# Row maxima of two PSUM banks in one VectorE instruction

**Profile.** The page is one execution under the profiler, slowest core; times in us unless marked ns, Lnnn a source line. Parts: engine busy times, 40 slices in busy tenths (PEclk is TensorE's granted clock), DMA queues, the critical chain, the costliest instruction groups (busy, mean ns, idle before and its releaser), DMA issues. The chain is left out here.

```text
span 1727.4 us, 23300 instructions
## 1 busy us (share of the span) xinstructions
PE 1512.5 (88%) x6235; PEld 860.5 (50%) x6235; DVE 1310.7 (76%) x1908; ACT 869.8 (50%) x1531; POOL 607.4 (35%) x486
## 2 busy tenths in 40 slices
PE   3669999999999799999999999966888989889896
PEld 2422222222222387787787877843454544455554
DVE  5766777777777667767777677676899899899986
ACT  3536666666666666666666666641233232332331
POOL 7221111111111133333333333324465465565554
PEclk7769999999999999999999999986888788888887
DMA  2522101110110301011010110000000000000000
GB/s 75 127 52 38 38 14 26 37 37 12 27 37 1 133 5 68 0 67 66 1 68 14 53 67 1 0 19 0 1 1 7 1 7 6 0 6 7 1 7 13
DMA packets 39157, 49.23 MB, mean 28 GB/s; under 512 B 8237, under 2 KB 34991, under 8 KB 37296
## 3 DMA queue, kind: packets, MB, share of 16 engines
q1 hardware_dynamic: 37792, 48.12, 9.9%
q10 hardware_dynamic: 1296, 0.34, 0.1%
HBM read 39.52 MB, written 8.52 MB: 28 GB/s over the span
## 5 line engine op out<-in xcount | busy, mean ns | idle before, releaser
L661 DVE TENSOR_REDUCE mx_a<-ps 128x1 f32<-128x512 f32 x512 | 326.7, 684 | 130.0 <-PE ps L771 126.8
L599 ACT ACTIVATE PR_a<-ps 128x512 f32<-128x512 f32 x512 | 283.4, 600 | 97.4 <-PE ps L791 88.4
L1022 DVE SCALAR_TENSOR_TENSOR h_e<-ps,bias,act_a_e 128x512 f32<-128x512 f32 x256 | 192.0, 750 | 145.5 <-PE ps L1056 97.8
L1490 PE MATMUL ps<-prod,ident 128*128 128x256 f32 x512 | 246.6, 650 | 9.8 <-DVE sc L1343 6.4
L771 PE MATMUL ps<-KS,QZ 96*128 96x512 bf16 x512 | 204.8, 401 | 26.0 <-DMA iota_a<-in_iota 12.0
L954 POOL TENSOR_TENSOR y_w_e<-y_e,weB_e 128x512 f32<-128x512 f32 x64 | 83.0, 1297 | 375.2 <-ACT y_e L981 375.2
L791 PE MATMUL ps<-QZ,KS 99*128 99x512 bf16 x512 | 194.5, 385 | 21.1 <-ACT PR_a L599 20.5
L1054 PE MATMUL ps<-xf_hi,w_hi_e 128*128 (+1 forms) x512 | 203.4, 397 | 9.7 <-DVE h_e L1022 5.2
L1055 PE MATMUL ps<-xf_lo,w_hi_e 128*128 (+1 forms) x512 | 204.0, 398 | 0.0
L1056 PE MATMUL ps<-xf_hi,w_lo_e 128*128 (+1 forms) x512 | 203.3, 397 | 0.0
L1043 DVE TENSOR_TENSOR h_lo_e<-h_e,h_hi_e 128x512 fp32r<-128x512 f32 x256 | 199.1, 778 | 0.0
(11 more groups left out here) (206 smaller groups left out, 2449.1 us busy)
## 6 DMA issues: line engine op xcount, KB each, us to landing
weB_e<-wscr SPq DMA_DIRECT2D x8, 2048.0 KB, 9.5
QZ<-qscr SPq DMA_DIRECT2D x96, 64.0 KB
qscr<-part_p SPq DMA_DIRECT2D x16, 192.0 KB, 2.7
kscr<-part_p SPq DMA_DIRECT2D x16, 192.0 KB, 2.7
KS<-kscr SPq DMA_DIRECT2D x16, 192.0 KB
x_tok<-in_x SPq DMA_DIRECT2D x8, 256.0 KB, 6.1
KS<-kscr SPq DMA_DIRECT2D x16, 128.0 KB
out<-oS SPq DMA_DIRECT2D x8, 256.0 KB, 2.3
```

The source lines that it names most:

```text
L599: nc.scalar.activation(PR[:, u % 2, j, :], ps[:, pos % 3, :], ACT.Exp, scale=scale).then_inc(s_pr, 1)
L661: nc.vector.reduce_max(mx[:, g % 2, col:col + 1], ps[:, SM + i % 2, :], AX.X).then_inc(s_mxr, 1)
L1022: nc.vector.scalar_tensor_tensor(h32[:, ft % 2, :], ps[:, B_BANK + ft % 2, :], bias[:, ep, FT + ft:FT + ft + 1], act_a[:, ft % 2, :], ALU. ...
L1490: last = nc.tensor.matmul(ps[:, SC, 0:HH], ident[:, :], terms[:, d, :], start=d == 0, stop=d == D - 1)
```

**Old kernel.**

| | before |
|---|---|
| median of three runs | 1734.56 us (1729.85 to 1736.33) |
| profiled execution, its span | 1727.4 us |
| TensorE matmul busy | 1512.5 us (88%) |
| VectorE busy | 1310.7 us (76%) |
| ScalarE busy | 869.8 us (50%) |
| one-bank reductions (VectorE) | 512, 326.7 us busy |
| maximum products (TensorE) | 512, 204.8 us busy |
| mean granted TensorE clock | 0.909 |

**Reference program.**

```python
xn = _layernorm(x, axis=-1)
q = (xn @ Wq.T + bq).reshape(b, n, H, HD)      # b = 8, n = 512, H = 16, HD = 8
k = (xn @ Wk.T + bk).reshape(b, n, H, HD)
v = (xn @ Wv.T + bv).reshape(b, n, H, HD)
score = jnp.einsum('bihd,bjhd->bhij', q, k)
attn = jax.nn.softmax(score / SQRT_D, axis=-1)
o = jnp.einsum('bhij,bjhd->bihd', attn, v).reshape(b, n, f)
x = x + o @ Wo.T + bo + _L0_ffn_ref(xn, ...)   # mixture of 8 experts, then layer 1 in the same manner
```

**Change tried.** VectorE skips the even positions. At an odd position it waits for that position's product and reduces both banks in one instruction over 128 x 2 x 512 elements, which writes two columns of `mx` four apart. The instruction adds 2 to `s_mxr`, so TensorE sees both banks released at once. TensorE's instructions, their order and the constants that they wait for are unchanged.

```diff
                             for i in which:
+                                if i % 2 == 0:
+                                    continue
                                 n = x * 16 + (4 * u + i)
-                                col = (u // 2) * 8 + (i % 2) * 4 + 2 * (u % 2) + i // 2
+                                col = (u // 2) * 8 + 2 * (u % 2) + i // 2
                                 dve.wait_ge(s_mxp, n + 1)
-                                nc.vector.reduce_max(mx[:, g % 2, col:col + 1], ps[:, SM + i % 2, :], AX.X).then_inc(s_mxr, 1)
+                                nc.vector.tensor_reduce(mx[:, g % 2, col:col + 5:4], ps[:, SM:SM + 2, :], AX.X, ALU.max).then_inc(s_mxr, 2)
```

**Predicted.** The exchange of two score banks between TensorE and VectorE was taken as the bound; 240 us over 120 steps plus 16 us gave 1990 us at full clock, 2280 at half; forecast between, 2130 us, range 1970 to 2270.

**After the run.** Run time went up by 24.0%.

The changed kernel takes 2149.09 us (median of four runs, 2147.04 to 2151.51) against 1732.56 us before: a ratio of 1.2395, 95% interval 1.237 to 1.2419. The profiled execution has a span of 2146.6 us, 419.2 us more than the 1727.4 us of before.

A forecast was written before the change was run, and what follows sets the result against it.

The forecast's parts named there:

- The saving on VectorE: First attention, VectorE: the change removes 256 instructions; VectorE was busy 71.5%, neither engine full, so the exchange bounds the stage.
- The step at full clock: First attention loop: pairs of 2.2 and 3.4 us make a step 5.6 us instead of 3.57; 120 steps add 240 us.
- The two-bank reduction: VectorE, first attention: one reduction over both banks put at 1.22 us, against 2 x 0.683 for two.
- The wait ahead of the value products: Second pair of a loop step, which has the value products between its halves: some 0.2 us of wait.
- the restart: First attention, after each two-bank reduction: about 0.1 us to restart, an estimate.
- VectorE's start: First attention: 0.43 us from the second product of a pair to the start of its reduction.
- Its price for the lost overlap: First attention at full clock: 240 us over 120 loop steps and 16 us for the eight steps ahead.
- The step at half clock: First attention loop at clock 0.50: some 2.4 us of each step come twice, 8.0 us a step, 2280 us in all.
- The eight steps ahead of the loop: First attention, before its loop: about 2 us more for each step, 16 us.
- The way to end not slower: First attention: scores and value products fill TensorE during each reduction, giving 1697 us; program order stands against it.
- the term of 0.15 us saved per pair: First attention, VectorE: 256 x 0.15 us saved would alone remain if TensorE were filled during each reduction, giving 1697 us.
- The rival that the instruction itself is slow: Set up for a follow-up, no chance given: the two-bank instruction is slow; two one-bank ones would give 1730 to 1780 us.

**Why the prediction was right.**

It forecast 2130 us (1970 to 2270) and a slower kernel; measured were 2149.09 us. A step below is four positions of the first attention: four maximum products and their reductions, in two pairs of banks.

**The cause.** The first attention of the kernel is an exchange of two PSUM banks between TensorE and VectorE. One instruction for both banks makes VectorE wait until both are filled and TensorE wait until both are reduced, and TensorE, in program order, has one score product to do meanwhile. The two engines now work in turn. With 1280 repeated products added, most of them in TensorE's waits, the granted clock of the loop stood at 1.00 and the stretch from the first to the last reduction took 721.3 us, against 456.9 before and 871.8 after the change. So the lost overlap costs 264 us, and the other 150 are the lower clock, a mean of 0.67 between 250 and 350 us. (The whole kernel with the added products took 2010.72 us, 138 less than the changed one, as some of them, in steps without a wait, cost 12 us.)

**The saving on VectorE was put aside, rightly.** Before, these reductions kept VectorE busy 71.5% of the stage, and it was not the bound. Its reductions went from 326.7 to 313.7 us of busy time, 13 us, while its idle time before them went from 130.0 to 556.0 us.

**The step at full clock** was put at 5.6 us, 2.2 for the pair of banks without the value products between its halves and 3.4 for the one with them. The trace has 2.22 and 3.31, 5.53 in all. The two-bank reduction, estimated at 1.22 us, takes 1.226. The wait ahead of the value products was put at 0.2 us and the restart at 0.1; the trace has about 0.1 and 0.05, while VectorE's start took 0.48 us and not 0.43. These small errors nearly cancel. Its price for the lost overlap, 256 us with the eight steps ahead of the loop, is near the 264 measured.

**The step at half clock** was put at 8.0 us, 2.4 more than at full clock, and is 7.68, 2.15 more. The forecast lay between the totals for all steps at full and all at half clock, 1990 and 2280 us. Where between, it had no row for: the share of time at half clock, two thirds, was not worked out. That the middle of the two lay near is luck: the forecast held 140 us for the clock, and it cost 150.

**The eight steps ahead of the loop**, which only make maxima, were put at 16 us more. From the first maximum product to the first score product the kernel before needs 22.8 us (106.12 to 128.90) and the changed one 37.4 (104.68 to 142.08): 14.6 us more.

**The way to end not slower** was said to be that scores and value products fill TensorE during each reduction, and program order was said to stand against it. Putting both maximum products of a pair first, then the scores and the value products, with VectorE's instructions unchanged, brought 1833.76 us: most of the loss, 315 of 417 us, hung on that order, about half of it by way of the clock, which stayed at 1.00. But it would not have ended at the 1697 us named there. The joint start stays (VectorE still waits 0.87 us on average before each reduction), and the term of 0.15 us saved per pair was too large: two one-bank instructions under the same joint waits took 2164.58 us, 15.5 us more than the one over both, 0.06 us a pair.

**The rival that the instruction itself is slow** falls with the same run: two one-bank instructions with joint start and release are as slow as the one.

**The clock.** In the trace of the changed kernel the granted clock changes between 1.00 (316 to 318 us) and 0.50 (320 to 322 us) in the loop. TensorE's waits for reductions there are mostly 0.96 to 1.17 us after a product's shown end, and at most 1.6 us. The Trainium skill, "TensorE: Matmul & The Clock Gate", section "A second HAM failure mode: psum-queue depth-cycling", tells of a kernel in which short idles between groups of matmuls make the clock go up and down in this way; the trace agrees, with both levels in turn and a mean of 0.67. The same page of the Trainium skill, section "Wait — 56ns, not 53.3ns?", gives 426.7 and 215.7 ns from start to start of matmuls of 512 columns at the two levels; the trace agrees, with 0.43 us (960.44 to 960.87) and 0.22 us (311.36 to 311.58).

**What to carry to other kernels.**

Merging two instructions also merges their waits: where two engines trade two buffers, an instruction over both turns double buffering (one buffer is filled while the other is read) into single buffering, however cheap it is by itself. Before such a merge, count what the producer has to issue, in program order, between the last fill and the next wait; if that is less than the merged instruction lasts, either move independent work there (315 us here, the clock included) or leave the buffers apart. Price a new wait on TensorE with the clock's fall as well.

**What had not been expected of the hardware.**

More matmuls made the kernel faster: 1280 added products, most of them under waits, lifted the granted clock between 250 and 350 us from 0.67 to 1.00 and took 138.4 us off. With waits that were mostly 0.96 to 1.17 us before a product, the clock of the changed kernel stood at half for two thirds of that time, while the kernel before, with TensorE shown busy 91.8 of 100 us there, stood at 1.00 (from 140 to 565 us; in its first steps, with maxima only, it too had 0.50). One reduction over two banks (1.226 us) saves little over two one-bank reductions back to back (1.29 us for both).
